# The mask of local scores as four 64x64 quadrant products in place of two 128x128

## What was changed

Each mask product of 128x128 becomes two tiles of 64x64. For the even heads the identity and the mask come from partitions 0 to 63, for the odd heads from 64 to 127; the tile's output goes to the lower or the upper half of the bank. Where input and output halves differ, the mask is needed on the other partitions, so a second copy with its halves exchanged is made once by two DMAs. The tables of turns of all blocks are set anew; the number of warm-up products on the unused turns stays a list in the same table.

```diff
-    mask = sb("mask", [P, T, P], BF16)
+    mask = sb("mask", [P, 2, T, P], BF16)
...
+        def turn_mask(_, p):
+            since(sp, s_rot, 0)
+            for to, of in ((slice(0, HALF), slice(HALF, P)), (slice(HALF, P), slice(0, HALF))):
+                sp.dma_start(mask[to, 1, :, :], mask[of, 0, :, :]).then_inc(mask_in, 16)
...
+                        pe.wait_ge(mask_in, 3 * 16)
...
                 for odd in range(2):
-                    nc.tensor.matmul(sbank[odd][:, :], g.ident_b[:, :], mask[:, j:j + 1, :].to_broadcast([P, PAIRS, P]),
-                                     start=True, stop=False)
+                    rows = slice(odd * HALF, (odd + 1) * HALF)
+                    for half in range(2):
+                        nc.tensor.matmul(sbank[odd][half * HALF:(half + 1) * HALF, :], g.ident_b[rows, rows],
+                                         mask[rows, odd ^ half, j:j + 1, :].to_broadcast([HALF, PAIRS, P]),
+                                         start=True, stop=False)
...
-            nc.vector.tensor_copy(mask[:, :, :], mask32[:, :, :])
+            nc.vector.tensor_copy(mask[:, 0, :, :], mask32[:, :, :])
...
-            (probs_t(1), 0, (395, 419, 437, 449, 506, 525, 539, 554,)),
-            (values(0), 0, (408, 422, 440, 451, 507, 529, 544, 556,)),
-            (probs_t(2), 0, (405, 423, 439, 452, 513, 527, 542, 557,)),
+            (probs_t(1), 0, (400, 419, 437, 449, 505, 525, 539, 554,)),
+            (values(0), 0, (407, 421, 440, 451, 507, 529, 545, 556,)),
+            (probs_t(2), 0, (408, 423, 439, 452, 512, 528, 542, 557,)),
```

More of the change, by code:

```diff
@@ L345, in sync @@
             (load(12), 0, (13,)),
-            (row(2), 0, (21, 26, 32, 35,)),
+            (row(2), 0, (22, 26, 31, 35,)),
             (load(13), 0, (14,)),
-            (row(3), 0, (22, 27, 31, 36,)),
+            (row(3), 0, (21, 27, 32, 36,)),
             (load_late, 0, (17,)),
@@ L588, in tensor @@
[L588 to L597, removed]
@@ L618, in tensor @@
[L618 to L626, removed]
+            (first_modulations, 0, (21,)),
@@ new lines, in tensor @@
+            (xT, 0, (26, 38, 80, 129,)),
+            (proj_q, 0, (27, 40, 89, 132,)),
+            (out_bias, 0, (36,)),
+            (proj_k, 0, (31, 46, 95, 137,)),
+            (pick_keys(0), 0, (41,)),
+            (pick_queries(0), 0, (42,)),
+            (pick_keys(1), 0, (43,)),
+            (pick_queries(1), 0, (44,)),
+            (proj_v, 0, (32, 51, 119, 162,)),
+            (scores(0), 0, (49, 100, 138, 196,)),
+            (scores(1), 0, (50, 101, 141, 200,)),
+            (scores(2), 0, (52, 104, 144, 201,)),
@@ new lines, in tensor @@
+            (scores(3), 0, (54, 105, 147, 203,)),
+            (scores(4), 0, (58, 109, 152, 207,)),
+            (neg_t(0), 0, (60, 108, 156, 205,)),
+            (scores(5), 0, (59, 111, 153, 210,)),
+            (neg_t(1), 0, (63, 120, 163, 218,)),
+            (scores(6), 0, (62, 113, 157, 212,)),
+            (scores(7), 0, (66, 115, 165, 220,)),
+            (scores_t(0), 0, (67, 121, 164, 219,)),
+            (scores(8), 0, (68, 116, 166, 223,)),
+            (scores_t(1), 0, (70, 122, 170, 225,)),
@@ new lines, in tensor @@
+            (scores(9), 0, (69, 128, 168, 227,)),
+            (scores_t(2), 0, (72, 127, 172, 230,)),
+            (scores_t(3), 0, (73, 139, 178, 236,)),
+            (neg_t(2), 0, (76, 133, 180, 235,)),
+            (scores(10), 0, (71, 130, 174, 229,)),
+            (scores_t(4), 0, (78, 140, 179, 237,)),
+            (scores(11), 0, (83, 134, 176, 233,)),
+            (scores_t(5), 0, (81, 143, 181, 246,)),
+            (values(0), 0, (86, 135, 186, 244,)),
+            (scores_t(6), 0, (102, 146, 197, 248,)),
@@ new lines, in tensor @@
+            (back(0), 0, (87, 136, 188, 247,)),
+            (values(1), 0, (94, 148, 195, 256,)),
+            (neg_t(3), 0, (90, 142, 192, 252,)),
+            (scores_t(7), 0, (103, 149, 199, 251,)),
+            (back(1), 0, (99, 151, 198, 259,)),
+            (scores_t(8), 0, (106, 150, 204, 253,)),
+            (values(2), 0, (114, 158, 211, 264,)),
+            (scores_t(9), 0, (107, 154, 206, 260,)),
+            (scores_t(10), 0, (110, 159, 215, 263,)),
+            (back(2), 0, (117, 161, 214, 267,)),
@@ new lines, in tensor @@
+            (scores_t(11), 0, (112, 160, 216, 265,)),
+            (values(3), 0, (126, 167, 222, 270,)),
+            (back(3), 0, (131, 175, 226, 272,)),
+            (modulations, 0, (45,)),
+            (out_t, 0, (169, 184, 231, 274,)),
+            (proj_o, 0, (173, 193, 234, 277,)),
+            (y_t, 0, (177, 208, 242, 280,)),
+            (stay_warm, 0, (0, 1, 2, 3, 4, 5, 6, 7, 8, 9, 10, 11, 12, 13, 14, 15, 16, 17, 18, 19, 20, 22, 23, 24, 25, 28, 29, 30, 33, 34, 35, 37, 39, 47, 48, 53, 55, 56, 57, 61, 64, 65, 74, 75, 77, 79, 82, 84, 85, 88, 91, 92, 93, 96, 98, 118, 123, 124, 125, 145, 155, 171, 182, 183, 185, 190, 191, 240, 241, 250, 286, 287, 289, 290, 291, 295, 299, 302, 307, 318, 319, 320, 321, 322, 323, 324, 327, 329, 333, 334, 340, 341, 342, 343, 345, 346, 348, 350, 351, 353, 354, 355, 356, 357, 358, 359, 360, 361, 362, 363, 364,)),
@@ L785, in vector @@
             (queries(1), 0, (14,)),
-            (queries(2), 0, (16,)),
+            (queries(2), 0, (15,)),
             (queries(3), 0, (20,)),
@@ L812, in vector @@
[L812 to L815, removed]
+            (measure, 0, (1, 5, 11, 25,)),
+            (normalise, 0, (3, 7, 29, 32,)),
+            (out_bias, 0, (18,)),
+            (rotate(0), 0, (6, 12, 36, 53,)),
+            (rotate(1), 0, (8, 16, 37, 54,)),
+            (masks, 0, (10,)),
+            (maxima(0), 0, (17, 38, 56, 80,)),
+            (maxima(1), 0, (19, 39, 57, 81,)),
@@ new lines, in vector @@
+            (maxima(2), 0, (21, 40, 58, 83,)),
+            (maxima(3), 0, (22, 42, 60, 86,)),
+            (maxima(4), 0, (23, 43, 62, 87,)),
+            (maxima(5), 0, (24, 44, 63, 90,)),
+            (maxima(6), 0, (26, 45, 64, 94,)),
+            (maxima(7), 0, (27, 46, 67, 95,)),
+            (maxima(8), 0, (28, 47, 69, 98,)),
+            (maxima(9), 0, (30, 49, 70, 100,)),
+            (maxima(10), 0, (33, 51, 75, 103,)),
+            (maxima(11), 0, (35, 52, 76, 105,)),
+            (divide(0), 0, (34, 55, 77, 112,)),
@@ L816, in vector @@
+            (divide(1), 0, (41, 61, 82, 116,)),
+            (divide(2), 0, (48, 66, 92, 122,)),
+            (divide(3), 0, (50, 71, 99, 124,)),
+            (modulations, 0, (31,)),
+            (gated_bias, 0, (68,)),
+            (add, 0, (72, 88, 108, 129,)),
+            (stats, 0, (73, 89, 109, 131,)),
         )
@@ L858, in gpsimd @@
             (clear, 1, (0,)),
[L859 to L874, removed]
+            (inverse_root, 0, (1, 2, 7, 8,)),
+            (add_terms, 0, (3, 5, 15, 30,)),
+            (low_half, 0, (4, 6, 16, 34,)),
+            (blocked(0), 0, (9, 23, 37, 55,)),
+            (blocked(1), 0, (10, 24, 38, 56,)),
+            (blocked(2), 0, (11, 25, 39, 57,)),
+            (blocked(3), 0, (12, 26, 40, 60,)),
+            (blocked(4), 0, (13, 27, 42, 61,)),
+            (blocked(5), 0, (14, 28, 43, 63,)),
+            (blocked(6), 0, (17, 29, 45, 64,)),
+            (blocked(7), 0, (18, 31, 46, 67,)),
+            (blocked(8), 0, (19, 32, 48, 68,)),
+            (blocked(9), 0, (20, 33, 49, 69,)),
+            (blocked(10), 0, (21, 35, 51, 70,)),
+            (blocked(11), 0, (22, 36, 52, 71,)),
+            (deviation, 0, (41, 50, 59, 77,)),
         )
@@ L962, in scalar @@
             (modulations, 0, (0,)),
-            (regroup, 0, (1, 2,)),
-            (modulate, 0, (3, 6, 17, 38,)),
-            (copy_v, 0, (4, 15, 37, 58,)),
+            (regroup, 0, (1, 3,)),
+            (modulate, 0, (2, 6, 20, 39,)),
+            (copy_v, 0, (4, 9, 38, 58,)),
             (keys(0), 0, (7,)),
             (keys(1), 0, (8,)),
[L968 to L971, removed]
@@ L983, in scalar @@
[L983 to L990, removed]
+            (high_half, 0, (5, 10, 24, 50,)),
+            (copy_neg(0), 0, (11, 28, 52, 80,)),
+            (copy_neg(1), 0, (12, 33, 57, 87,)),
@@ new lines, in scalar @@
+            (exps(0), 0, (13, 35, 60, 90,)),
+            (exps(1), 0, (14, 36, 61, 91,)),
+            (exps(2), 0, (15, 40, 64, 93,)),
+            (exps(3), 0, (16, 43, 65, 98,)),
+            (copy_neg(2), 0, (19, 41, 66, 96,)),
+            (exps(4), 0, (17, 44, 68, 99,)),
+            (exps(5), 0, (18, 45, 71, 103,)),
+            (copy_pv(0), 0, (21, 42, 69, 101,)),
+            (exps(6), 0, (25, 47, 76, 104,)),
+            (copy_pv(1), 0, (23, 48, 75, 108,)),
+            (copy_neg(3), 0, (22, 46, 73, 106,)),
@@ L991, in scalar @@
+            (exps(7), 0, (26, 49, 78, 107,)),
+            (exps(8), 0, (27, 51, 79, 110,)),
+            (copy_pv(2), 0, (32, 54, 83, 114,)),
+            (exps(9), 0, (29, 53, 81, 111,)),
+            (exps(10), 0, (30, 55, 84, 113,)),
+            (exps(11), 0, (31, 56, 85, 115,)),
```

(219 more changed lines are left out.)

152 lines of the change are left out of this document (4 added, 148 removed).

## The computation

```python
bk, bv = look_around(bk), look_around(bv)      # own window and the one before
sim = jnp.einsum('bhwid,bhwjd->bhwij', bq, bk)
mask = (i < j) | (i > j + WINDOW) | (j == -1)
sim = jnp.where(mask, -jnp.finfo(sim.dtype).max, sim)
attn = jax.nn.softmax(sim, axis=-1)
out = jnp.einsum('bhwij,bhwjd->bhwid', attn, bv)
```

## Where the time went without the edit

| what | value |
|---|---|
| time, median of 3 (lowest to highest) | 364.04 us (362.15 to 367.05) |
| profiled execution | 364.59 us, span of its slowest core 362.9 us |
| spans of the 8 cores | 359.2 to 362.9 us |
| TensorE busy | 330.1 us, 91% |
| VectorE, ScalarE, GpSimd busy | 73%, 66%, 56% |
| chain that ended last, TensorE's share | 57% |

### One profiled run, no edit

The page is one execution under the profiler, slowest core; times in us unless marked ns, Lnnn a source line. Parts: engine busy times, 40 slices in busy tenths (PEclk is TensorE's granted clock), DMA queues, the critical chain, the costliest instruction groups (busy, mean ns, idle before and its releaser), DMA issues.

```text
span 362.9 us, 8585 instructions; the slowest of 8 cores (359.2 to 362.9 us)
## 1 busy us (share of the span) xinstructions
PE 330.1 (91%) x3025; PEld 245.0 (68%) x3025; DVE 263.8 (73%) x672; ACT 238.3 (66%) x631; POOL 202.5 (56%) x237
## 2 busy tenths in 40 slices
PE   8898899998999989998778899999988889999993
PEld 4586576666776755755555677888866557878892
DVE  6586267665785476888999998635799999853354
ACT  3206254664867887797786887896464887878552
POOL 5413362552556334446959997933659789773220
PEclk9989999999999999999999999999999999999998
DMA  5710101011002800020001201030001010021001
GB/s 124 188 57 30 61 26 65 2 54 40 0 3 53 260 20 3 0 87 0 3 1 31 60 3 31 18 84 2 0 3 43 2 46 3 2 46 45 3 15 45
DMA packets 13891, 14.12 MB, mean 39 GB/s; under 512 B 3486, under 2 KB 11544, under 8 KB 13848
## 3 DMA queue, kind: packets, MB, share of 16 engines
q1 hardware_dynamic: 13848, 13.56, 13.8%
HBM read 7.46 MB, written 0.52 MB: 22 GB/s over the span
## 4 chain that ended last, share of the span: by engine, by line
PE 57%; DVE 14%; issue 8%; SPq 8%; POOL 6%; ACT 4%; DMA 2%; DVEq 0%; POOLq 0%; ACTq 0%
SPq L267 6%; PE bank L2057 5%; PE bank L1991 4%; PE bank L2006 4%; PE bank L1869 4%; PE bank L126 4%; PE bank L1967 3%; PE bank L187 3%; PE bank L1950 3%; PE bank L2068 3%; PE bank L1920 2%; DMA a_q_apart<-a_qk_halves 2%; PE bank L520 2%; DVE l_ss L2181 2%; DVE l_rb L2176 2%
## 5 line engine op out<-in xcount | busy, mean ns | idle before, releaser
L1869 PE MATMUL bank<-l_wsplit,l_hsplit 128*128 128x512 f32 x144 | 43.2, 418 | 5.2 <-ACT l_v L2426 1.9
L841 POOL TENSOR_SCALAR_AFFINE_SELECT a_probs<-a_probs 128x512 f32<-128x512 f32 x48 | 29.6, 634 | 32.1 <-ACT a_probs L927 32.0
L2436 ACT ACTIVATE l_probs<-bank,l_negm 128x128 f32<-128x128 f32 x128 | 45.1, 380 | 3.3 <-DVE l_negm L2213 3.2
L2326 POOL TENSOR_TENSOR l_qk<-l_ra,l_rb 128x512 f32<-128x512 f32 x32 | 41.4, 1297 | 8.7 <-DVE l_rb L2176 8.4
L753 DVE TENSOR_REDUCE a_negm<-bank 128x2 fp32r<-128x512 f32 (+1 forms) x48 | 32.1, 687 | 17.4 <-PE bank L475 10.5
L2341 POOL TENSOR_TENSOR l_probs<-l_probs,l_rec 128x512 f32<-128x512 f32 x32 | 33.0, 1040 | 14.7 <-DVE l_rec L2220 14.6
L2334 POOL TENSOR_TENSOR l_qk<-l_qk,l_rn 128x512 f32<-128x512 f32 x32 | 32.9, 1042 | 8.3 <-DVE l_rn L2197 8.2
L120 ACT ACT_TABLE_LOAD x27 | 34.6, 1283 | 1.3 <-PEq L2605 0.8
L927 ACT ACTIVATE a_probs<-bank 128x512 f32<-128x512 f32 x48 | 26.8, 588 | 11.9 <-PE bank L520 11.7
L126 PE MATMUL bank<-still 128*128 128x512 bf16 x111 | 32.9, 401 | 1.3 <-DVE still L779 1.3
L1869 PEld LDWEIGHTS bank<-l_wsplit,l_hsplit 128*128 128x128 f32 x144 | 24.3, 189 | 11.3 <-issue 5.9
(11 more groups left out here) (273 smaller groups left out, 865.3 us busy)
## 6 DMA issues: line engine op xcount, KB each, us to landing
l_ve<-l_v SPq DMA_DIRECT2D x8, 256.0 KB, 3.1
l_wqkv<-in_wqkv SPq DMA_DIRECT2D x2, 768.0 KB, 4.9
a_k_dense<-a_qk_halves SPq DMA_DIRECT2D x9, 128.0 KB
a_q_apart<-a_qk_halves SPq DMA_DIRECT2D x36, 32.0 KB
l_ve<-l_v SPq DMA_DIRECT2D x8, 128.0 KB, 3.2
l_w<-in_w SPq DMA_DIRECT2D x2, 341.0 KB, 4.9
x_tok<-in_x SPq DMA_DIRECT2D x4, 128.0 KB, 3.1
a_rope<-in_rope SPq DMA_DIRECT2D x8, 64.0 KB, 2.5
```

The source lines that it names most:

```text
L841: nc.gpsimd.affine_select(heads, heads, [[0, QUAD], [later, P]], ALU.is_ge, 0.0, base=0, channel_multiplier=-later).then_inc(s_keep, 1)
L1869: last = nc.tensor.matmul(bank[:, :], x[:, p, hh, t * P:(t + 1) * P], wsplit[:, wh, m, :], start=n == 0, stop=n == SPLIT - 1)
L2326: nc.gpsimd.tensor_tensor(qk[:, p, c, :, :], ra[:, c % 2, :, :], rb[:, c % 2, :, :], ALU.add).then_inc(s_sum, 1)
L2436: last = nc.scalar.activation(probs[:, c, k, :], sbank[c % 2][:, k * P:(k + 1) * P], ACT.Exp, bias=negm[:, p, c, k:k + 1], accum_out=rsum[ ...
```

## Forecast, written ahead of the run

The prediction took TensorE to bound nine of the 16 local-attention stages, VectorE and GpSimd the others. Nine savings of 0.15 to 0.22 us give 1.4 to 2.0; 364.0 less 1.7, turns at zero, is 362.3 us, range 358.5 to 366.5.

## Measured

The edit hardly moved the run time (-0.4%).

The changed kernel takes 361.78 us (median of 20 runs) against 363.25 us for the kernel before in the same comparison. The ratio is 0.996, with a 95% interval of 0.9941 to 0.9979, so the change is a gain of about 1.5 us, small but clear of noise. The profiled execution took 363.3 us, with core spans of 358.3 to 361.6 us. Ratios, intervals and means over executions leave slow executions out, so they can differ a little from the quotient of two medians.

The account below looks back on a forecast made before the run.

Parts of the forecast that it names:

- The price of a stage: Local-attention block, each stage's mask: four quadrants take 0.29 us instead of the pair's 0.44, saving 0.15 us, at best 0.22.
- Nine stages in which TensorE's time is the kernel's time: Local-attention block: nine of 16 stages stand in the chain with their mask pair, saving 1.4 to 2.0 us together.
- The new order of turns at zero, plus or minus 2 us: All engines: single instructions move by a few places, put at zero, plus or minus 2 us, from waits on the chain.
- The rival, quadrants of one row strip that do not overlap: Local-attention masks: 0.88 us per stage, 0.44 more on nine stages, plus a poorer order of turns: 368.5 us.

## Looking back

### Why the prediction came out as it did

The forecast was 362.3 us, 1.7 less than the 364.0 then known for the kernel before; 361.78 was measured, 1.5 less than the 363.25 of the same comparison. The main cause of the gain: the four 64x64 quadrants take one pass of 512 columns where the two full products took two. Issued twice, the group of four added 0.21 us to a stage and the pair 0.42 us; with the old tables of turns kept, the quadrants alone brought the kernel from 363.72 to 361.14 us, a ratio of 0.9925 (0.9893 to 0.9957).

- **The price of a stage: the mechanism right, the size too small.** The prediction took 0.15 us saved, at best 0.22, with the four quadrants running together and 0.025 us from one to the next, against 0.44 us for the pair. It read 0.43 to 0.49 us for a pair off the chain of waits, where the nine pieces reach 0.56; from the first mask product to the first score product it is 0.53. Comparing one sequence of TensorE with the same neighbours gives 0.25 us: mask to scores 0.29 us shorter, the scores themselves 0.06 shorter, and 0.10 lost again in front of the mask. All four quadrants started within 0.02 us, so a step is under 0.01 us.
- **A cost that it did not see.** The switch between full products and 64x64 tiles costs about 0.10 us, before between the mask and the scores, now between the transposes and the mask. The change moves it and does not remove it; only where 128x64 products stand ahead of the mask is one switch saved, and the stage gains 0.35 us. Whoever reads only the gap from mask to scores (0.53 to 0.24 us) counts 0.29 us; the gap in front of the mask takes 0.10 of it back.
- **Nine stages in which TensorE's time is the kernel's time: too many for the old order.** The prediction took them from the chain of waits and from a stretch of 20 us in which TensorE was busy throughout. With the quadrants and the old order TensorE's busy time from the first mask to the last fell by 4.0 us, but that stretch by only 1.4 us (144.1 to 142.7), what five or six stages at 0.25 us would give. The rest became waits: in one interval TensorE had run through before, and with the quadrants it stood 0.27 us for GpSimd's normalised queries and keys. A busy engine was not yet the limit; other engines stood just behind it. With the new order the quadrants took 3.2 to 3.7 us off (145.2 to 145.7, down to 142.0), nearly the 3.8 us of all 15 intervals at 0.25.
- **The new order of turns at zero, plus or minus 2 us: the step that failed.** With the mask left as a pair, the new tables made the kernel slower, 366.85 us against 363.72, a loss of 3.1 us (ratio 1.0076, 1.0041 to 1.011). With the quadrants a loss is not shown: 361.14 with the old tables against 361.78 with the new, and those two intervals overlap. The profiles show two sides. The local block, from first to last mask, is 0.7 us shorter with the new order. But it starts later, at 183.8 us (median of the cores) against 180.7 with the quadrants and old tables; with the new order in the local block alone the first mask is at 180.7 to 181.7 us and the kernel takes 360.34 us, so the later start belongs to the new order in the two blocks ahead of it. Nearly half of it goes with the clock: from 20 to 25 us six of eight cores were granted 0.66 to 0.91 of the full clock, with the old order of block 0 one to three of eight, and such a dip cost a core about 1.4 us against another core of the same run.
- **That the number came so near is in part luck.** Too small a price of a stage was multiplied by too many stages, and the tables were charged nothing. The forecast's 1.7 us for the quadrants lies within what they gave with the old turns (2.6 us by the medians, 1.6 to 3.9 by the interval, 2.0 among cores at full clock), so the total says little about its terms.
- **The rival, quadrants of one row strip that do not overlap, is out.** A second group of four added 0.21 us to a stage, where four after one another would have added about 0.86. The Trainium skill, TensorEngine Tiling (Array Packing), section Tiling Modes, says that different tiles can load weights and multiply in parallel; the trace agrees.

What stays open is why the clock early in block 0 is lower with the new order. Over all executions the mean granted clock was 0.9935 to 0.9949 in the three kernels that have the new order of block 0 and 0.9957 to 0.9976 in the five with the old one, so it goes with that order; TensorE was busy for 16.3 to 16.4 of the first 20 us with the new order and for 17.1 with the old. But some cores kept the full clock there with the new order too, one to three of the eight in each profiled execution, so the order does not decide it alone. The other half of the later start is not traced to a wait. Nor can the parts of a table set be priced one by one: the new attention order joined to the old tables of the other blocks gave 367.9 us, more than either whole set.

### What to carry to other kernels

Where a product only opens a bank for 64x64 products (a mask, a bias), cut it into the same tiles: it then costs one pass in place of two, provided that each quadrant has its data on its own partitions. Price it over a whole sequence with equal neighbours, since the switch of tile size moves with it. Judge a change that frees an engine and a new order of instructions apart, each also with the other's old form: here the same quadrants took 1.4 us off the stretch between the masks in one order and over 3 in the other, and the order alone was a loss of 3.1 us. And before counting a busy engine's time as the kernel's, look how close behind it the other engines come: of 4.0 us freed on TensorE, 2.6 became waits in the old order.

### What the runs showed of the hardware

The switch from 128x128 products to 64x64 tiles costs about 0.10 us, in front of the first 64x64 product (0.43 to 0.53 us from transposes to mask); what the way back costs no run tells, since both kernels have it. A group of four quadrant products of 512 columns takes 0.21 us when another follows, as long as one full product does. While the full mask products ran, no weights of the 64x64 score products were loaded; with quadrants the loads start under the mask. The weight loads of the scores, before and then after (busy us, mean ns; idle before them):

```profile
L1950 PEld LDWEIGHTS bank<-l_qkT 64*64 64x64 f32 x640 | 15.0, 133 | 6.8 <-issue 6.8
```

```profile
L1962 PEld LDWEIGHTS bank<-l_qkT 64*64 64x64 f32 x640 | 16.4, 134 | 1.1
```

Idle time in front of them fell from 6.8 us to 1.1 over 16 stages. And the less an engine is the limit, the less its time is worth: with the old turns, going from the pair to the pair twice turned about three quarters of the added TensorE time (4.8 of 6.3 us) into time from the first mask to the last, going from one group of quadrants to two only a third (1.1 of 3.2 us). A dip of the granted clock early in block 0 costs a core about as much as the whole change gives: in the kernel with the new tables and the full products, a core granted 0.79 of full from 20 to 25 us fell 1.4 us behind a core at full clock, and the delay stayed until the first mask (182.9 us against 180.6, after 0.9 us of difference already at 19 to 20 us).
